# Sorting all 784 tiles of the first edge list by one-hot matmuls, in place of 448 by matmul and 336 by GpSimd scatters

## The chip, the cores and the metric

The kernel runs on one core of one Trainium2 chip. The metric is the device time of one launch in microseconds (us). TensorE (PE in the profile) does the matmuls, VectorE (DVE) and ScalarE (ACT) the elementwise work, GpSimd (POOL) issues the indirect DMAs, SyncE (SP) issues plain DMAs. Each engine runs its own program and they meet through semaphores.

## The reference, cut to what matters

A graph layer and a mixture of experts over 6250 nodes of 256 features. The part that the change touches is the mean over edges, done once for each direction of 100000 edges:

```python
src, dst = (edge_index[0], edge_index[1])
def _srgnn_conv(x, W, b, src, dst, num_nodes):
    xl = x @ W.T + b
    msgs = xl[src]
    agg = jax.ops.segment_sum(msgs, dst, num_segments=num_nodes)
    cnt = jax.ops.segment_sum(jnp.ones((src.shape[0],), x.dtype), dst, num_segments=num_nodes)
    return agg / jnp.maximum(cnt, 1.0)[:, None]
input_in = _srgnn_conv(hidden, W_in, b_in, src, dst, n)
input_out = _srgnn_conv(hidden, W_out, b_out, dst, src, n)
```

`hidden` is the layer-normed x. GRU gates follow, then a second layer norm, a router that picks two of six experts per node, and the experts. All of that is as it was.

## The kernel before, in words

The 100000 edges are padded to 784 tiles of 128 (`NS = 784`). For each direction d the kernel sorts the edges by the bucket of 128 nodes to which their receiver belongs (50 buckets, `NB`), gathers the senders' rows in that order from a table in DRAM (`split_rows`, normed rows as two halves in float16), and sums them per bucket by one-hot matmuls. The stages, in the order of time:

- **Positions of list 0** (`positions(0)` in the VectorE program). VectorE makes a one-hot mask of all edges for each bucket (L900), TensorE counts them (L1553) and later places them (L1580, L1581), and VectorE merges the places (L942). That gives each edge its slot in the sorted list: tile `slot_of` and row `row_of`; `payload` holds sender and receiver packed in an integer.
- **Positions of list 1** (`positions(1)`), the same work for the other direction. Between its groups VectorE runs `low_rows` (L873) ten times, which ends the table of normed rows that ScalarE (L584, L588) and SyncE (L503, L505) make at the same time.
- **Scatter of part of list 0.** GpSimd waits for `list_at_ready`, which VectorE gives once `positions(0)` is done, and issues one indirect DMA of 128 integers for each of the tiles 448 to 783 (L392, 336 of them) into a list in DRAM that SyncE zeroed before. SyncE waits for all of them (`scatter_landed`) and then reads the list into `raw_list` (L510).
- **Sort of the rest of list 0 by matmul.** For each of the tiles 0 to 447 (`SORTED_TILES = 448`), in groups of four, VectorE makes two one-hot payload tiles of 128 columns (`sort_step`, L974) and, for two tiles of the four, a slot staircase of 788 columns (L978); ScalarE makes the staircase of the other two (L614). TensorE adds four matmuls of 393 columns for each tile (L1600) into four PSUM banks that hold for each row the payload of all slots. 16 buffers rotate; `sort_used` gives them back. This loop begins after `positions(1)` is wholly merged, on all three engines.
- **Decode of list 0** (`decode(0)`). VectorE waits for `sort_summed` (TensorE's last sort product) and for `list_in` (the list from DRAM), takes differences of neighbouring slots in PSUM, adds `raw_list`, and makes `gather_row[0]`. Its first 96 tiles (`LEAD`) come first, so that GpSimd can begin.
- **Gathers and sums of direction 0.** GpSimd issues one indirect DMA for each of 782 tiles (L431) into a ring of 16 slots; TensorE sums them (L1674, L1675). In each step ("visit") of this stage the three engines also sort three tiles of list 1 by matmul.
- **Decode of list 1, gathers and sums of direction 1** (ring of 32 slots), together with the GRU gates and routing of each node pair, then the **experts**.

GpSimd's program is in this order, one thing behind the other: constants, scatters, the gathers of direction 0 (they wait for `table_stored`, `fold_done` and `decoded`), those of direction 1, the expert stage.

Of the kernel before, what the change touches and what calls it, by code (L numbers as in the profile page):

```python
# [16 lines left out]
I32 = mybir.dt.int32  # L17
U16 = mybir.dt.uint16
U32 = mybir.dt.uint32
ALU = mybir.AluOpType  # L20
# [3 lines left out]
P = 128  # L24
# [5 lines left out]
NS = 784  # L30
# [9 lines left out]
BATCHES = NS // BATCH  # L40
VISITS = BATCHES - 1 + NB
KEY = 256
SORTED_TILES = 448
TILES = -(-EDGES // P)
VISIT_TILES = 3
GROUP = 4
# [2 lines left out]
COUNT_GROUPS = -(-NB // GROUP)  # L49
PLACE_GROUPS = NB // 2  # L50
GROUPS = COUNT_GROUPS + PLACE_GROUPS
SORT_GROUPS = SORTED_TILES // GROUP
COUNT_LOW = (4, 6, 8, 10, 12)
PLACE_LOW = (1, 3, 5, 7, 9)
STEPS = NS + 4
ACT_TILES = (1, 3)
LIST = 2 * NS * P
SENTINEL = 8191
EPS = 1e-5
ROOT_SEED = 0x5F3759DF  # L60
# [25 lines left out]
assert MORE == NB - 3 and SORT_GROUPS % SETS == 0 and NB % 4 == 2  # L86


def gnn_moe_program(nc, x, edges, w, out, table, lists, means, routed):
    ctx = ExitStack()  # L90
    with ctx:
        def sb(name, shape, dt):
# [2 lines left out]
        def sem(name):  # L95
            return ctx.enter_context(nc.semaphore(name))
# [8 lines left out]
        zeros16 = sb("zeros16", [P, 512], F16)  # L105
# [27 lines left out]
        def twin_sb(name, shape):  # L133
# [28 lines left out]
        iota_half = carve("live", [STEPS], F16)  # L162
        position = carve("sort", [NS], F32)
        slot_of, row_of, pay_hi, pay_lo = [[carve(user, [NS]) for user in ("sort", "live")] for _ in range(4)]
        list_at = carve("sort", [NS], I32)
        payload = carve("sort", [2, NS], I32)
        raw_list = list_at
        late = at["live"]
        step_gap = carve("live", [NS])
        first_slot = sb("first_slot", [P, 2], F32)  # L170
# [127 lines left out]

        names = ("consts const_step spread_ready edges_in ln_mean ln_stats rows_scaled h_ready hi_ready split_ready table_stored "
                 "dve_step onehot_ready onehot_used slots16_ready slot_prefix_ready base_ready "  # L300
                 "list_at_ready list_zeroed list_in  merged sort_ready sort_used sort_summed column_ready half_ready receivers_ready "
                 "decoded  turn owners_marked owners_summed rows_landed slot_done "
                 "node_onehot_used key_ready node_onehot_ready bucket_done inv_ready hi_mean_ready "
                 "inv_step evac_done fold_in fold_zero small_in fold_summed bias_folded fold_done experts_in x_used "
# [8 lines left out]
        spill_landed = [sem(f"spill_landed{i}") for i in range(2)]  # L313
        x_landed = [sem(f"x_landed{i}") for i in range(2)]
        S = {n: sem(n) for n in names}
        scatter_landed = sem("scatter_landed")
        ring_landed = [[sem(f"ring_landed{d}_{i}") for i in range(ring_slots[d] // BATCH)] for d in range(2)]
        store_landed = [sem(f"store_landed{i}") for i in range(2)]
        rows_in = [[sem(f"rows_in{i}_{k}") for k in range(STREAMS)] for i in range(2)]
# [20 lines left out]
        def _(pool):  # L340
            g = nc.gpsimd
# [43 lines left out]
            g.affine_select(out=spread_base[:], in_=spread_base[:], compare_op=ALU.not_equal, fill=1.0,  # L385
                            base=-HALF, pattern=[[-1, NB]], channel_multiplier=1).then_inc(S["spread_ready"], 1)

            pool.wait_ge(S["list_zeroed"], 12 * 16)
            pool.wait_ge(S["list_at_ready"], 1)

            for t_ in range(SORTED_TILES, NS):
                g.indirect_dma_start(  # L392
                    out=lists[0][:], out_offset=bass.IndirectOffsetOnAxis(ap=list_at[:, t_:t_ + 1], axis=0),
                    in_=payload[:, 0, t_:t_ + 1], in_offset=None,
                ).then_inc(scatter_landed, 16)

            def route_constants():
                c = S["route_consts"]
                g.memset(ones_square, 1.0).then_inc(c, 1)
# [22 lines left out]
            for d in range(2):  # L422
                pool.wait_ge(S["decoded"], 2 * d + 1)
                for i in range(TILES):
# [13 lines left out]
            g.iota(part_lane, [[P, LIST_PARTS], [-1, 2]], base=0, channel_multiplier=1,  # L438
                   allow_small_or_imprecise_dtypes=True).then_inc(S["trash_ready"], 1)
            pool.wait_ge(S["iters_ready"], 1)  # L440
            pool.wait_ge(S["xn_landed"], (NB // 2 + 1) * 16)
            pool.wait_ge(S["coef_landed"], (NB // 2 + 1) * 16)
            pool.wait_ge(S["out_landed"], (NB // 2 + 1) * 16)
# [28 lines left out]
        @block.sync  # L472
        def _(sp):
            sp.dma_start(key, edges).then_inc(S["edges_in"], 16)
            x_b = x[0:NP, :].rearrange("(s t p) d -> s p t d", t=LB, p=P)
            table_b = table.rearrange("(s t p) d -> s p t d", t=LB, p=P)
            for k in range(2):
                sp.dma_start(ln_x[k], x_b[k]).then_inc(ln_in[k], 16)
            sp.wait_ge(S["consts"], N_CONSTS)
            entries = lists[0].rearrange("(p n) o -> p (n o)", p=P)[:, 0:NS]  # L480
            for q in range(4):
                sp.dma_start(entries[:, q * (NS // 4):(q + 1) * (NS // 4)],
                             zeros16[:, 0:NS // 2].bitcast(I32)).then_inc(S["list_zeroed"], 16)

            for q in range(2):
                sp.dma_start(means[NP + q * P:NP + q * P + P, :], zeros16[:].bitcast(F32)
                             ).then_inc(S["list_zeroed"], 16)
                sp.dma_start(out[NP + q * P:NP + q * P + P, :], zeros16[:].bitcast(F32)
                             ).then_inc(S["list_zeroed"], 16)
                sp.dma_start(routed[NP + q * P:NP + q * P + P, 0:D], zeros16[:].bitcast(F32)  # L490
                             ).then_inc(S["list_zeroed"], 16)
                sp.dma_start(routed[NP + q * P:NP + q * P + P, D:ROW], zeros16[:, 0:2 * (ROW - D)].bitcast(F32)
                             ).then_inc(S["list_zeroed"], 16)
            for s_ in range(2, LN_GROUPS):
                sp.wait_ge(S["ln_stats"], s_ - 1)
                sp.dma_start(ln_x[s_ % 2], x_b[s_]).then_inc(ln_in[s_ % 2], 16)
            for k in range(2):
                sp.wait_ge(S["ln_stats"], LN_GROUPS - 1 + k)
                sp.dma_start(ln_x[k], x_b[k]).then_inc(ln_in[k], 16)
            for s_ in range(LN_GROUPS):  # L500
                if s_ + 2 < LN_GROUPS:
                    sp.wait_ge(S["h_ready"], s_ + 1)
                    sp.dma_start(ln_x[s_ % 2], x_b[s_ + 2]).then_inc(ln_in[s_ % 2], 16)  # L503
                sp.wait_ge(S["split_ready"], s_ + 1)
                sp.dma_start(table_b[s_], ln_split[s_ % 2]).then_inc(store_landed[s_ % 2], 16)  # L505
                sp.wait_ge(store_landed[s_ % 2], (s_ // 2 + 1) * 16)
                sp.sem_inc(S["table_stored"], 1)

            sp.wait_ge(scatter_landed, (NS - SORTED_TILES) * 16)
            sp.dma_start(raw_list, entries).then_inc(S["list_in"], 16)  # L510
            sp.wait_ge(S["list_in"], 16)

            sp.wait_ge(S["decoded"], 2)
            sp.dma_start(r_w1, w["r_w1"].rearrange("(c p) n -> p c n", p=P)).then_inc(S["experts_in"], 16)
            sp.dma_start(e_b3.rearrange("p e d -> p (e d)"), w["e_b3"].to_broadcast([P, NE * D])).then_inc(S["experts_in"], 16)
            for n, name in enumerate(("e_w1", "e_w2", "e_w3")):
                sp.dma_start(e_w[n].rearrange("p e c m -> p (e c) m"), w[name].rearrange("e (c p) n -> p (e c) n", p=P)
                             ).then_inc(S["experts_in"], 16)
            for d in range(2):
                parts = ring_slots[d] // BATCH  # L520

                def landed(r, k, tiles=BATCH):
                    sp.wait_ge(ring_landed[d][k], r * (16 * BATCH) + 16 * tiles)
                    sp.sem_inc(S["rows_landed"], 1)

                whole = (BATCHES - 1) // parts
                with sp.Fori(0, whole) as r:
                    for k in range(parts):
                        landed(r, k)
                for k in range(BATCHES - 1 - whole * parts):  # L530
                    landed(whole, k)
                landed(whole, (BATCHES - 1) % parts, TILES - (BATCHES - 1) * BATCH)
# [308 lines left out]
        def _(v):  # L841
            e = nc.vector
            steps = [0]

            def step(ins):
                steps[0] += 1
                ins.then_inc(S["dve_step"], 1)
                v.wait_ge(S["dve_step"], steps[0])
# [27 lines left out]
            def positions(d):  # L876
# [80 lines left out]
                step(e.tensor_copy(s0, position))  # L957
                e.tensor_single_scalar(s1, s0, 7, ALU.arith_shift_right)
                step(e.tensor_single_scalar(s2, s0, P - 1, ALU.bitwise_and))
                if d == 0:  # L960
                    e.scalar_tensor_tensor(out=list_at, in0=s2, scalar=float(2 * NS), in1=s1,
                                           op0=ALU.mult, op1=ALU.add).then_inc(S["list_at_ready"], 1)
                    v.wait_ge(S["list_at_ready"], 1)
                e.tensor_copy(slot_of[d], s1)
                step(e.tensor_copy(row_of[d], s2))  # L965

# [32 lines left out]
            def decode(d):  # L999
# [10 lines left out]
                                     ALU.is_ge))  # L1010
                v.sem_inc(S["owners_marked"], 1)
                v.wait_ge(S["sort_summed"], d + 1)
                if d == 0:
                    v.wait_ge(S["list_in"], 16)

                def each(parts, make):
                    for h, a_, b_ in parts:
# [10 lines left out]
                for n_, parts in enumerate((((0, 0, LEAD),), ((0, LEAD, HS), (1, 0, HS)))):  # L1028
                    cols = slice(n_ * LEAD, NS if n_ else LEAD)
                    difference(parts, s0, sort_lo, 0.5)  # L1030
                    if d == 0:
                        step(e.tensor_tensor(s0[:, cols], s0[:, cols], raw_list[:, cols], ALU.add))
                    difference(parts, s2, sort_hi, 1024.0)
                    step(e.tensor_tensor(s1[:, cols], s2[:, cols], s0[:, cols], ALU.add))
                    e.tensor_single_scalar(gather_row[d][:, cols], s1[:, cols], 8, ALU.arith_shift_right  # L1035
                                           ).then_inc(S["decoded"], 1)
# [478 lines left out]
        def _(pe):  # L1515
            t = nc.tensor
# [112 lines left out]
                ins.then_inc(S["owners_summed"], 1)  # L1629

            def sort_tile(t, i, at_):
                pe.wait_ge(S["sort_ready"], t + (SORTED_TILES + 1))
                if i == 1:
                    pe.wait_ge(S["column_ready"], at_ + (SORT_GROUPS * len(ACT_TILES) + 1))
                buf = at_ * GROUP % SORT_BUFS + i
# [331 lines left out]
```

## Time and profile before

| what | us |
|---|---|
| median of 3 runs of the kernel before | 3089.86 |
| lowest and highest of them | 3088.94, 3093.74 |
| span of the profiled execution (first to last instruction) | 4434.5 |

The profiled execution is 1344.6 us longer than the median of the timed ones. Its own time is its span; the page shows nothing around it. The profile shows one execution, with busy time per engine and line, and for each idle time which event ended it. "Remote" means that the releaser is an event that the profile can't tie to an instruction, "issue" that the engine waited for nothing that the profile shows. Start times are in us from the first instruction.

### The profile page before, as it was taken

To read this page: it belongs to the slowest core of one execution; us is meant where nothing else is said; L and a number is where in the kernel's file an instruction comes from. 1 tells how busy PE (TensorE), PEld (TensorE's weight loads), DVE (VectorE), ACT (ScalarE), POOL (GpSimd) and SP (SyncE) were. 2 spreads that over 40 slices of the span, in tenths; PEclk is the share of its full clock that TensorE was granted. 3 is DMA by queue.
4 is the path that set the end of the run, shared out by engine and by line. 5 is a ranking of instruction groups with operands and counts; after the bars stand their busy time and mean duration, and the time that the engine had idled before them with its cause. 6 is when DMAs were issued, how large, how long until landed. Compare 5 with 4: busy or idle time off the path is not lost. (4 is left out here: it accounts for less than half of the span.)

```text
span 4434.5 us, 68226 instructions
## 1 busy us (share of the span) xinstructions
PE 2745.1 (62%) x14312; PEld 1616.8 (36%) x14313; DVE 2093.1 (47%) x6910; ACT 908.1 (20%) x1572; POOL 2164.5 (49%) x2165
## 2 busy tenths in 40 slices
PE   5211159977777777777764555555555555566896
PEld 2100025533333333333322333333333333345775
DVE  8201179975565556655552333443333433354221
ACT  4100026631112111111110010110111101112443
POOL 0777700035665555655645444444444444433786
PEclk9655589988888888888877777777777777787998
DMA  3100000022222222222222222222222222212444
GB/s 116 30 24 24 18 16 0 0 95 80 86 81 82 78 79 81 79 83 81 84 72 83 77 82 72 74 79 74 83 72 76 75 75 82 71 60 45 80 80 61
DMA packets 178175, 298.24 MB, mean 67 GB/s; under 512 B 51779, under 2 KB 123460, under 8 KB 178118
## 3 DMA queue, kind: packets, MB, share of 16 engines
q0 software_dynamic: 106560, 234.06, 19.8%
q10 hardware_dynamic: 44790, 35.90, 2.6%
q1 hardware_dynamic: 26768, 27.70, 2.0%
q14 instruction: 43, 0.35, 0.0%
q8 instruction: 14, 0.23, 0.0%
HBM read 255.56 MB, written 41.94 MB: 67 GB/s over the span
## 5 line engine op out<-in xcount | busy, mean ns | idle before, releaser
L431 POOL DMA_INDIRECT ring<-split_rows,live x782 | 791.5, 1012 | 923.4 <-DVE live L1035 381.8
L431 POOL DMA_INDIRECT over<-split_rows,gather_row x782 | 747.5, 956 | 933.0 <-PE bank L1674 681.5
L1600 PE MATMUL bank<-over,over 128*128 (+1 forms) x4920 | 1008.9, 354 | 143.1 <-issue 123.6
L1600 PEld LDWEIGHTS bank<-over,over 128*128 (+1 forms) x4920 | 485.9, 102 | 597.7 <-issue 351.9
L974 DVE TENSOR_SCALAR over<-iota_cols,live,live 128x128 f16 x1564 | 411.4, 319 | 119.9 <-issue 113.1
L392 POOL DMA_INDIRECT list<-sort,sort x336 | 332.7, 990 | 218.3 <-issue 111.0
L1674 PE MATMUL bank<-ring,dense 128*128 x980 | 329.5, 430 | 126.7 <-issue 100.1
L1714 PE MATMUL bank<-dense,dense 128*128 128x512 f32 (+1 forms) x600 | 262.0, 437 | 184.5 <-DVE dense L1183 174.1
L1675 PE MATMUL bank<-ones_col,dense 128*128 128x1 f16 x1960 | 334.9, 171 | 2.7 <-issue 2.5
L1674 PE MATMUL bank<-over,dense 128*128 x980 | 277.7, 386 | 94.5 <-issue 77.8
L614 ACT ACTIVATE over<-live,live 128x788 f16 x245 | 221.6, 945 | 492.2 <-remote 271.7
L606 ACT ACTIVATE hi_mean<-bank,inv_count 128x256 f32<-128x256 f32 x100 | 47.4, 474 | 1331.4 <-DVE inv_count L1097 586.9
L1733 PE MATMUL bank<-ident,mean_b 128*128 128x128 f32 x100 | 30.4, 400 | 432.5 <-DVE mean_b L1171 345.3
L1161 DVE TENSOR_SCALAR inv_count<-bank 128x1 f32<-128x1 f32 x50 | 7.9, 158 | 586.9 <-remote 536.7
L614 ACT ACTIVATE over<-live,sort 128x788 f16<-128x788 f16 x224 | 200.6, 944 | 200.7 <-DVE sort L942 102.9
L1715 PE MATMUL bank<-w_gate_low,dense 128*128 128x512 f32 (+1 forms) x600 | 239.7, 400 | 0.0
L978 DVE TENSOR_SCALAR over<-iota_cols,live 128x788 f16 x537 | 230.1, 428 | 19.3 <-issue 18.6
L1716 PE MATMUL bank<-dense,dense 128*128 128x512 f32 (+1 forms) x600 | 238.0, 397 | 0.0
L1070 DVE TENSOR_TENSOR dense<-live,node_key 128x512 f32 x245 | 168.9, 689 | 138.6 <-issue 51.1
L974 DVE TENSOR_SCALAR over<-iota_cols,sort,sort 128x128 f16<-128x128 f16 x896 | 227.1, 308 | 13.9 <-DVE live L965 0.5
L1714 PEld LDWEIGHTS bank<-dense,dense 128*128 128x128 f32 x600 | 146.2, 244 | 217.7 <-DVE dense L1183 180.0
L1889 PE MATMUL bank<-over,over 128*128 128x256 f32 x864 | 204.8, 401 | 29.7 <-issue 27.3
(304 smaller groups left out, 3927.7 us busy)
## 6 DMA issues: line engine op xcount, KB each, us to landing
norm<-in_x SPq DMA_DIRECT2D x20, 640.0 KB
ring<-split_rows,live POOLq DMA_INDIRECT x782
over<-split_rows,gather_row POOLq DMA_INDIRECT x782
split_rows<-over SPq DMA_DIRECT2D x10, 640.0 KB
in_edge_means<-dense ACTq DMA_DIRECT2D x50, 128.0 KB
dense<-in_x ACTq DMA_DIRECT2D x50, 128.0 KB
dense<-in_edge_means ACTq DMA_DIRECT2D x50, 128.0 KB
out<-dense ACTq DMA_DIRECT2D x25, 256.0 KB
```

The costliest lines, as they stand in the source:

```text
L392: g.indirect_dma_start(out=lists[0][:], out_offset=bass.IndirectOffsetOnAxis(ap=list_at[:, t_:t_ + 1], axis=0), in_=payload[:, 0, t_:t_ + ...
L431: g.indirect_dma_start(out=rings[d][:, i % ring_slots[d], :], out_offset=None, in_=table[:], in_offset=bass.IndirectOffsetOnAxis(ap=gather ...
L614: a.activation(out_, iota_half, ACT.Sign, scale=-1.0, bias=slot_of[d][:, bass.ds(t, 1)]).then_inc(S["column_ready"], 1)
L974: ins = e.tensor_scalar(rows_(half), iota_cols[:, 0:P], row_of[d][:, bass.ds(t, 1)], pay[:, bass.ds(t, 1)], ALU.is_equal, ALU.mult)
L978: ins = e.tensor_scalar(slots, iota_cols[:], slot_of[d][:, bass.ds(t, 1)], 2.0, ALU.is_le, ALU.mult)
L1600: ins = t.matmul(bank[h][:, 0:HS + 1], rows_(half), slots(h), start=False, stop=False, skip_group_check=True)
L1674: summed = t.matmul(sums[k][:, :], oh, rows, start=False, stop=False, skip_group_check=True)
L1675: ins = t.matmul(counts[k][:, 0:1], oh, ones_col[:], start=False, stop=False, skip_group_check=True)
L1714: t.matmul(o, a_hi, b_hi, start=first, stop=False, skip_group_check=True)
L1715: t.matmul(o, a_hi, b_lo, start=False, stop=False, skip_group_check=True)
L1716: return t.matmul(o, a_lo, b_hi, start=False, stop=last, skip_group_check=True)
L1889: ins = t.matmul(stream_bank[k][:, m * 2 * P:(m + 1) * 2 * P], w_stage[:, k, n_, c, m * P:m * P + P], right[:, k, c, :], start=(c == 0), s ...
```

## The change

The constant `SORTED_TILES` goes and the sort loop runs over all 784 tiles (196 groups of four in place of 112, 49 turns of the loop in place of 28). The GpSimd scatters, the list in DRAM, its zeroing by SyncE, its read, the wait for it and the addition of `raw_list` in decode are gone. The zeroing of the pads that other stages need stays, with a semaphore of its own name.

```diff
-SORTED_TILES = 448
-SORT_GROUPS = SORTED_TILES // GROUP
+SORT_GROUPS = NS // GROUP
...
-            pool.wait_ge(S["list_zeroed"], 12 * 16)
-            pool.wait_ge(S["list_at_ready"], 1)
-
-            for t_ in range(SORTED_TILES, NS):
-                g.indirect_dma_start(
-                    out=lists[0][:], out_offset=bass.IndirectOffsetOnAxis(ap=list_at[:, t_:t_ + 1], axis=0),
-                    in_=payload[:, 0, t_:t_ + 1], in_offset=None,
-                ).then_inc(scatter_landed, 16)
-
...
             pool.wait_ge(S["iters_ready"], 1)
+            pool.wait_ge(S["pads_zeroed"], 8 * 16)
...
-            entries = lists[0].rearrange("(p n) o -> p (n o)", p=P)[:, 0:NS]
-            for q in range(4):
-                sp.dma_start(entries[:, q * (NS // 4):(q + 1) * (NS // 4)],
-                             zeros16[:, 0:NS // 2].bitcast(I32)).then_inc(S["list_zeroed"], 16)
...
-            sp.wait_ge(scatter_landed, (NS - SORTED_TILES) * 16)
-            sp.dma_start(raw_list, entries).then_inc(S["list_in"], 16)
-            sp.wait_ge(S["list_in"], 16)
...
-                if d == 0:
-                    e.scalar_tensor_tensor(out=list_at, in0=s2, scalar=float(2 * NS), in1=s1,
-                                           op0=ALU.mult, op1=ALU.add).then_inc(S["list_at_ready"], 1)
-                    v.wait_ge(S["list_at_ready"], 1)
...
-                if d == 0:
-                    v.wait_ge(S["list_in"], 16)
...
-                    if d == 0:
-                        step(e.tensor_tensor(s0[:, cols], s0[:, cols], raw_list[:, cols], ALU.add))
...
-                pe.wait_ge(S["sort_ready"], t + (SORTED_TILES + 1))
+                pe.wait_ge(S["sort_ready"], t + (NS + 1))
```

GpSimd's instructions between its constants and the second direction's gathers, before; `spread_base` is the last constant, `list` the list in DRAM, `ring` and `over` the two gather rings:

```order
L385 AFFINE_SELECT spread_base<-spread_base 128x50
L392 DMA list<-sort_79,sort_78 200704x1 x336
L431 DMA ring<-split_rows,live_82 128x512 x782
L431 DMA over_95<-split_rows,gather_row 128x512 x16
L399 MEMSET dense_127 128x128
```

The same place after the change (line numbers are those of the changed file):

```order
L380 AFFINE_SELECT spread_base<-spread_base 128x50
L417 DMA ring<-split_rows,live_81 128x512 x782
L417 DMA over_94<-split_rows,gather_row 128x512 x16
L385 MEMSET dense_126 128x128
```

Nothing stands between the constants and the first gather any more; the gathers keep their order and number.

SyncE's instructions around the read of the list, before; `split_rows` is the table of normed rows, `in_r_w` and `in_e_b` are weights of the router and the experts:

```order
L505 DMA split_rows<-over_93 128x5x512
L505 DMA split_rows<-over_94 128x5x512
L510 DMA sort_78<-list 128x784
L514 DMA dense_97<-in_r_w 128x2x128
L515 DMA dense_98<-in_e_b 128x1536
```

And after:

```order
L487 DMA split_rows<-over_92 128x5x512
L487 DMA split_rows<-over_93 128x5x512
L492 DMA dense_96<-in_r_w 128x2x128
L493 DMA dense_97<-in_e_b 128x1536
```

The read of the list is gone; the weights still wait for `decoded`, so they don't move ahead of the sort.

## Rows read from the trace of the kernel before

**Rows 1.** The page's first line.
```profile
span 4434.5 us, 68226 instructions
```
**Rows 2.** Busy time by stretches: stretch, length, busy us (instructions) by engine, PE clock, DMA, GB/s.
```profile
126.00:557.00 431.00, 57.28 (x182) 22.59 (x180) 58.52 (x113) 41.14 (x68) 322.79 (x327) 0.53 0.10 25
...
583.00:633.00 50.00, 25.91 (x124) 11.97 (x124) 46.90 (x68) 2.97 (x4) 0.00 (x0) 0.91 0.07 22
633.00:937.00 304.00, 303.24 (x1792) 174.50 (x1792) 283.72 (x1123) 197.67 (x221) 0.00 (x0) 0.99 0.00 0
937.00:2302.00 1365.00, 1013.63 (x5252) 462.62 (x5250) 800.85 (x2630) 250.12 (x297) 791.55 (x782) 0.85 0.28 84
2302.00:3956.00 1654.00, 891.14 (x4788) 592.42 (x4788) 640.85 (x2322) 182.12 (x377) 749.57 (x796) 0.77 0.25 77
3956.00:4434.00 478.00, 377.54 (x1820) 315.28 (x1820) 143.38 (x434) 180.44 (x401) 284.31 (x218) 0.89 0.38 64
```
**Rows 3.** The list's DMAs: durations in ns min/median/max, first and last start; time to landing.
```profile
L392 POOL DMA_INDIRECT list<-sort,sort x336: 954/962/2474, 114.7 to 557.4; - x168
...
DMA to landing us min/median/max: 3.0/10.5/10.7
```
**Rows 4.** Waits between 126 and 583: engine and line, releaser, us in total, times, longest.
```profile
DVE over L900 <- remote: 168.5, 9, 21.0
...
DVE sort L942 <- remote: 163.1, 9, 19.5
```
**Rows 5.** Timeline of VectorE: start, us, instruction [idle before <- releaser]. Positions of list 0.
```profile
13.34 2.76 DVE L900 TENSOR_SCALAR over<-sort,sort 128x784 f16<-128x784 f16 x8
...
43.26 2.10 DVE L942 COPY_PREDICATED sort<-over,bank 128x784 f32<-128x784 uint16 x2 [1.22 <-PE bank L1581]
...
111.13 0.57 DVE L957 CAST sort<-sort 128x784 int32<-128x784 f32 x1
```
**Rows 6.** Timeline of TensorE, positions of list 1: one group of counts.
```profile
161.38 2.79 PE L1553 MATMUL bank<-over,sort 128*128 128x392 f16 x8 [15.64 <-DVE over L900]
```
**Rows 7.** Timeline of VectorE, positions of list 1.
```profile
125.74 1.43 DVE L900 TENSOR_SCALAR over<-sort,sort 128x784 f16<-128x784 f16 x4
...
182.98 1.61 DVE L900 TENSOR_SCALAR over<-sort,sort 128x784 f16<-128x784 f16 x4 [19.35 <-remote]
...
581.31 2.08 DVE L942 COPY_PREDICATED sort<-over,bank 128x784 f32<-128x784 uint16 x2 [16.02 <-remote]
...
585.59 2.08 DVE L942 COPY_PREDICATED sort<-over,bank 128x784 f32<-128x784 uint16 x2 [1.40 <-remote]
...
629.62 0.57 DVE L957 CAST sort<-sort 128x784 int32<-128x784 f32 x1
```
**Rows 8.** VectorE's instructions of L873, as rows 3.
```profile
L873 DVE TENSOR_TENSOR over<-over,over x10: 1473/1488/1493, 162.2 to 587.7; 128x1280 f16<-128x1280 f32 x10
```
**Rows 9.** Timeline of TensorE, the sort by matmul.
```profile
633.76 303.48 PE L1600 MATMUL bank<-over,over 128*128 128x393 f16 x1792 [3.28 <-DVE over L978]
```
**Rows 10.** Groups between 633 and 937: count, busy us, mean ns, idle before.
```profile
L974 DVE TENSOR_SCALAR over<-iota_cols,sort,sort 128x128 f16<-128x128 f16 x896 | 227.1, 308 | 13.9 <-DVE live L965 0.5 <-issue 0.5
L614 ACT ACTIVATE over<-live,sort 128x788 f16<-128x788 f16 x221 | 198.1, 944 | 97.8 <-PE bank L1600 97.8
```
**Rows 11.** Timeline around the read of the list and decode.
```profile
592.60 0.33 SPq L510 DMA_DIRECT2D sort<-list  x1
...
937.37 0.26 DVE L1022 TENSOR_SCALAR live<-bank 128x96 f32<-128x96 f32 x1 [7.25 <-PEq L1642]
...
940.15 0.98 POOL L431 DMA_INDIRECT ring<-split_rows,live  x1 [381.80 <-DVE live L1035]
```
**Rows 12.** GpSimd's gathers, and what its idle time before them waited for (us, times).
```profile
L431 POOL DMA_INDIRECT ring<-split_rows,live x782: 941/949/5225, 940.2 to 2272.4; - x196
L431 POOL DMA_INDIRECT over<-split_rows,gather_row x782: 941/949/1472, 2302.1 to 3954.4; - x196
...
  PE bank L1674: 947.7, 125
  issue: 416.8, 1367
...
  remote: 81.4, 70
```
**Rows 13.** The costliest groups of the page: mean duration of the first direction's gathers.
```profile
L431 POOL DMA_INDIRECT ring<-split_rows,live x782 | 791.5, 1012 | 923.4 <-DVE live L1035 381.8
```

More of the change, by code:

```diff
@@ L56 @@
 ACT_TILES = (1, 3)
-LIST = 2 * NS * P
 SENTINEL = 8191
@@ L86, with gnn_moe_program @@
 assert MORE == NB - 3 and SORT_GROUPS % SETS == 0 and NB % 4 == 2
-def gnn_moe_program(nc, x, edges, w, out, table, lists, means, routed):
+def gnn_moe_program(nc, x, edges, w, out, table, means, routed):
     ctx = ExitStack()
@@ L164, in gnn_moe_program @@
         slot_of, row_of, pay_hi, pay_lo = [[carve(user, [NS]) for user in ("sort", "live")] for _ in range(4)]
-        list_at = carve("sort", [NS], I32)
         payload = carve("sort", [2, NS], I32)
-        raw_list = list_at
         late = at["live"]
@@ L300, in gnn_moe_program @@
                  "dve_step onehot_ready onehot_used slots16_ready slot_prefix_ready base_ready "
-                 "list_at_ready list_zeroed list_in  merged sort_ready sort_used sort_summed column_ready half_ready receivers_ready "
+                 "pads_zeroed merged sort_ready sort_used sort_summed column_ready half_ready receivers_ready "
                  "decoded  turn owners_marked owners_summed rows_landed slot_done "
@@ L315, in gnn_moe_program @@
         S = {n: sem(n) for n in names}
-        scatter_landed = sem("scatter_landed")
         ring_landed = [[sem(f"ring_landed{d}_{i}") for i in range(ring_slots[d] // BATCH)] for d in range(2)]
@@ L479, in _ @@
             sp.wait_ge(S["consts"], N_CONSTS)
-            entries = lists[0].rearrange("(p n) o -> p (n o)", p=P)[:, 0:NS]
-            for q in range(4):
-                sp.dma_start(entries[:, q * (NS // 4):(q + 1) * (NS // 4)],
-                             zeros16[:, 0:NS // 2].bitcast(I32)).then_inc(S["list_zeroed"], 16)
             for q in range(2):
                 sp.dma_start(means[NP + q * P:NP + q * P + P, :], zeros16[:].bitcast(F32)
-                             ).then_inc(S["list_zeroed"], 16)
+                             ).then_inc(S["pads_zeroed"], 16)
                 sp.dma_start(out[NP + q * P:NP + q * P + P, :], zeros16[:].bitcast(F32)
-                             ).then_inc(S["list_zeroed"], 16)
+                             ).then_inc(S["pads_zeroed"], 16)
                 sp.dma_start(routed[NP + q * P:NP + q * P + P, 0:D], zeros16[:].bitcast(F32)
-                             ).then_inc(S["list_zeroed"], 16)
+                             ).then_inc(S["pads_zeroed"], 16)
                 sp.dma_start(routed[NP + q * P:NP + q * P + P, D:ROW], zeros16[:, 0:2 * (ROW - D)].bitcast(F32)
-                             ).then_inc(S["list_zeroed"], 16)
+                             ).then_inc(S["pads_zeroed"], 16)
             for s_ in range(2, LN_GROUPS):
@@ L1960 @@
     table = nc.dram_tensor("split_rows", (NP, 2 * D), F16, kind="Internal").ap()
-    lists = [nc.dram_tensor(f"list_{d}", (LIST, 1), I32, kind="Internal").ap() for d in range(2)]
     routed = nc.dram_tensor("routed_rows", (NP + 2 * P, ROW), F32, kind="Internal").ap()
     means = nc.dram_tensor("in_edge_means", (NP + 2 * P, D), F32, kind="Internal").ap()
-    gnn_moe_program(nc, aps["in_x"], aps["in_edges"], {n[3:]: ap for n, ap in aps.items()}, out, table, lists, means, routed)
+    gnn_moe_program(nc, aps["in_x"], aps["in_edges"], {n[3:]: ap for n, ap in aps.items()}, out, table, means, routed)
     r = _run(nc, [arrays], core_ids=[0])
```

## The prediction

> **What bounds the kernel now.** I read the page's first line first, because it doesn't fit the timed runs: the profiled span is 4434.5 us [rows 1], the median 3089.9, so 1344.6 us of the profile are not in a timed run. Before costing anything I must say which waits these are, since the change works where the profile is strangest.
>
> Then the stretches [rows 2]. From 126 to 557 VectorE is busy 58.5 us of 431 and TensorE 57.3, while GpSimd issues scatters. The list of waits says why [rows 4]: VectorE stood 168.5 us before its masks (9 times) and 163.1 us before its merges (9 times), 19 to 21 us each, on "remote" events. The timeline shows one such wait. TensorE's count group starts at 161.38 and takes 2.79, so it is over at 164.2 [rows 6]; VectorE's next mask needs only TensorE's counts and starts at 182.98 [rows 7]. The signal of a finished matmul arrives 19 us late. In positions(0), with no DMA of GpSimd about, the same wait is 1.22 us [rows 5], and once the scatters are through it falls from 16.02 to 1.40 between two neighbouring merges at 581 and 585 [rows 7]. So late signals go with GpSimd's running DMAs.
>
> Are they in a timed run too? Take GpSimd as the bound of everything behind decode. A gather takes 0.949 us, and the gap behind it is 416.8 / 1367 = 0.305 [rows 12]: 1.254 us each, 1961 us for 1564. Between the two lists of gathers lie 2302.1 - 2272.4 = 29.7 us, and behind the last one 4434.5 - 3954.4 = 480 [rows 1, 12]. Together 2471 us, without a single wait for a ring slot. The timed run has 3089.9, so its first gather starts at about 619 us or sooner, not at 940 as in the profile [rows 11]. From the other side: GpSimd's waits for TensorE and for remote events among the gathers are 947.7 + 81.4 = 1029 us [rows 12]; take these out of the span, and then let the first gather start at the 588 derived below in place of 940 (352 us): 4434.5 - 1029 - 352 = 3053, which misses the median by 37. I therefore take the late signals to be the profiled execution's own, and rebuild the time before decode without them.
>
> **Before, without late signals.** Positions of list 0 take 111.13 - 13.34 = 97.8 us from first mask to cast [rows 5]. Those of list 1 begin at 125.74 [rows 7] and have ten low_rows of 1.49 more [rows 8]: 125.7 + 97.8 + 14.9 = 238.4. From the cast at 629.62 to the first sort product at 633.76 are 4.1 us [rows 7, 9], so sorting starts at 242.5. It is TensorE's: 303.5 us for 448 tiles [rows 9], 0.677 each, with TensorE busy 303.2 of 304 at clock 0.99 (that is 2.4 GHz), VectorE 283.7 and ScalarE 197.7 [rows 2]; 97.8 us of ScalarE's idle time waits for TensorE [rows 10]. The sort ends at 546. The scatters run beside it: 336 from 114.7 to 557.4, landing up to 10.7 us later [rows 3], so 568. In this rebuilt order some 240 of them overlap the busy sort; the nearest rows are gathers beside the same VectorE masks, mean 1.012 us against a median of 0.949 [rows 12, 13], 0.063 x 240 = 15 more. The read of the list costs about the landing minimum of 3 [rows 3], SyncE is free by then, and decode takes 940.15 - 937.37 = 2.8 to the first gather [rows 11]. First gather: 568 + 15 + 3 + 3 = 588 to 589. The scatter chain ends last, some 40 us behind the sort.
>
> **The change part by part.**
> - Removed: 336 scatters, the read of the list, the wait `list_in`. They leave the path; what is late next is the sort.
> - Added: 336 tiles for the sort, at 0.677 us: +227.6 us, all on TensorE's path, since nothing else bounds that loop and all three engines begin it only after positions(1). VectorE has 283.7/448 = 0.633 us of work a tile and ScalarE less, so they stay under TensorE. Twenty-one more turns of the loop cost nothing seen: the 303.5 us have 28 turns and no gap in them.
> - SyncE's four zeroing DMAs, VectorE's `list_at` and the two additions of `raw_list`: seven small instructions of 784 columns or fewer, about 1 us each by the like of rows 5 and 8. Only `list_at` and the first addition lie on VectorE's way to the first gather, so they are worth 2 us at most, and I cost them at nothing.
> - The wait `pads_zeroed` on GpSimd stands before the expert stage, for DMAs that SyncE issued ahead of the layer norm, some 4 ms earlier in the profile. Nothing, since only the expert stage's gathers are queued behind it.
> - GpSimd is idle from its constants to the first gather. No work can move into that hole: gathers need the decoded list, and the weights still wait for `decoded`.
>
> After: 242.5 + 303.5 + 227.6 = 773.6, then about 3.2 from TensorE's end to the first gather [rows 9, 11]: 777. Everything behind is the same work, so the difference is 777 - 588 = +189 us, and 3089.9 + 189 = 3279.
>
> **Bounds.** The most is the whole 227.6 (if positions(1) takes so long that the sort ended last before too), 3317. The least within this theory: the budget above lets the first gather of before start at up to 619, or near 640 if some of the last 480 us is late signals too, which gives +137 to +158, 3227.
>
> **Rivals.**
> 1. *The late signals are in timed runs too (faster).* Then positions(1) crawls beside the scatters as in the profile, and taking the scatters away frees it: the first gather moves from 940 to 777, -163 us, 2927. For it: the waits are real events of an execution, and every one lies beside GpSimd's DMAs. Against it: it puts 2150 us behind the first gather, where the gathers' own spacing needs 2471; the spacing would have to be 1.05 us in place of 1.254. It decides where the timed run's first gather comes later than 777.
> 2. *Scatters are slowed by VectorE.* If masks keep GpSimd from its work, the scatter chain before ended later than I think, and its removal is worth more. Scatters start every (557.4 - 114.7) / 335 = 1.32 us [rows 3], so 97 are through by 242; with none at all during the sort, the other 239 need 315 us behind 546, landing, read and decode 17 more, the first gather is at about 878, and the change gains 101: 2989. It turns to a gain when scatters beside the sort start only every 2.2 us (242 + 239 x 2.2 + 17 = 785). For it: single gathers of up to 5.2 us [rows 12]. Against: the mean beside masks is 1.012 and VectorE was busy 59% there [rows 2, 13]. A partial form (one every 1.9 us, first gather near 713) gives 3154.
> 3. *The sort runs slower when it is longer or starts from a colder engine.* At the gather stage's clock of 0.85 [rows 2] 531 us of sorting would be 94 longer; before, the same clock would end the sort 54 us later, at 600, some 15 us behind the scatters: 94 - 15 more than forecast, 3358.
>
> Behind rival 2 stands the Trainium skill, SBUF — State Buffer, section "SBUF: two separate sides": while VectorE runs an operation in a two-port mode, GpSimd can't write DMA descriptors. Taken literally it gives rival 2's 2989; the 1.012 against 0.949 says that most descriptors get through between the masks.
>
> **Chances.** My forecast 0.76, within 3227 to 3317. Rival 1 0.12, rival 2 0.08 (half of it its partial form, slower still), rival 3 0.04. So slower 0.84, faster 0.14, within 0.2% (6 us, about what a measurement of this kernel can tell from no change) 0.02. A range of 3190 to 3325 holds the forecast and part of rivals 2 and 3.
>
> **What the changed kernel's profile would show.** No 19 us waits before VectorE's masks and merges of positions(1); its cast (629.6 before) at about 238; the sort's products in one block of 531 us, from 242 to 774; GpSimd's first gather at 777. The profiled span would then *fall*, by about 163 us to 4270, while the timed runs get slower: the two disagree in sign, and that is the test of my reading. A timed run that falls with the span means that late signals are no artefact. A sort above 0.69 us a tile, or a cast later than 260, would break single terms.

## The result, and the profile after

| | us |
|---|---|
| changed kernel, median of 4 runs | 3301.34 (3296.85 to 3312.28) |
| kernel before, median of 4 runs on the same chip | 3089.40 |
| ratio | 1.067, 95% interval 1.0637 to 1.0704 |
| forecast | 3279, range 3190 to 3325 |

The change costs 212 us by the medians; the interval of the ratio is 197 to 217 us. The page of the changed kernel begins with its span and with the busy times by engine:

```profile
span 3299.6 us, 73549 instructions
...
PE 2704.0 (82%) x15656; PEld 1651.1 (50%) x15657; DVE 2271.3 (69%) x7747; ACT 1061.6 (32%) x1740; POOL 1850.7 (56%) x1829
```

This span is the timed 3301 within 2 us, where that of before was 4434.5 [rows 1]. So this profile can be read at face value, and the first thing to ask of every comparison with the first profile of before is whether a difference is the change or that profile. Busy time by stretches of the changed kernel (columns as in rows 2):

```profile
126.00:242.00 116.00, 68.61 (x312) 31.40 (x310) 103.34 (x178) 41.17 (x68) 0.00 (x0) 0.85 0.32 102
...
250.00:780.00 530.00, 527.45 (x3135) 304.04 (x3133) 497.37 (x1962) 345.78 (x386) 0.64 (x1) 1.00 0.00 0
780.00:1850.00 1070.00, 856.78 (x5284) 432.59 (x5284) 773.71 (x2638) 253.25 (x302) 808.37 (x815) 0.97 0.38 110
1850.00:2900.00 1050.00, 847.09 (x5058) 564.83 (x5058) 694.15 (x2573) 192.12 (x395) 752.66 (x766) 0.93 0.41 120
```

For 530 us TensorE does nothing but the sort (527.45 busy, clock 1.00, its 2.4 GHz level), GpSimd has nothing to do until the first gather, and the DMA engines are idle (share 0.00). The timeline of the changed kernel gives the marks that answer to [rows 7, 9, 11]: the cast that ends positions(1), the sort's products, decode, the first gather.

```profile
244.03 0.57 DVE L935 CAST sort<-sort 128x784 int32<-128x784 f32 x1
...
248.16 528.47 PE L1570 MATMUL bank<-over,over 128*128 128x393 f16 x3136 [2.72 <-DVE over L952]
...
776.76 0.26 DVE L994 TENSOR_SCALAR live<-bank 128x96 f32<-128x96 f32 x1 [7.26 <-PEq L1612]
...
779.36 1.15 POOL L417 DMA_INDIRECT ring<-split_rows,live  x1 [772.07 <-DVE live L1005]
```

And GpSimd's gathers with what its idle time before them waited for, which answer to [rows 12]:

```profile
L417 POOL DMA_INDIRECT ring<-split_rows,live x782: 942/946/5240, 779.4 to 1804.0; - x196
L417 POOL DMA_INDIRECT over<-split_rows,gather_row x782: 940/946/1481, 1823.0 to 2831.8; - x196
...
  issue: 467.5, 1535
...
  PE bank L1644: 8.2, 27
```

GpSimd waited 8.2 us for ring slots in place of the 947.7 of rows 12: behind the first gather GpSimd is the bound, from 779 to 2832, and whatever delays the first gather delays the end.

### The profile page after: what moved, and what is told of

The parts are those of the page before. It is cut to its first block and busy times, and to the rows that moved or that the text cites. A ratio compares the mean times of both kernels' runs of the same rounds, so it can differ in the third digit from the quotient of the medians.

```text
span 3299.6 us, 73549 instructions
## 1 busy us (share of the span) xinstructions
PE 2704.0 (82%) x15656; PEld 1651.1 (50%) x15657; DVE 2271.3 (69%) x7747; ACT 1061.6 (32%) x1740; POOL 1850.7 (56%) x1829
## 5 line engine op out<-in xcount | busy, mean ns | idle before, releaser
L1570 PE MATMUL bank<-over,over 128*128 128x393 f16 (+1 forms) x6264 | 1111.7, 331 | 10.0 <-DVE over L952 4.9
L1570 PEld LDWEIGHTS bank<-over,over 128*128 128x128 f16 (+1 forms) x6264 | 602.9, 97 | 451.7 <-issue 121.6
L592 ACT ACTIVATE over<-live,sort 128x788 f16<-128x788 f16 x392 | 351.4, 944 | 219.6 <-PE bank L1570 172.1
L948 DVE TENSOR_SCALAR over<-iota_cols,sort,sort 128x128 f16<-128x128 f16 x1568 | 398.3, 308 | 25.6 <-issue 1.1
L1644 PE MATMUL bank<-ring,dense 128*128 x980 | 276.3, 383 | 121.1 <-issue 74.5
L1644 PEld LDWEIGHTS bank<-over,dense 128*128 x980 | 97.9, 100 | 317.4 <-issue 233.7
L1644 PEld LDWEIGHTS bank<-ring,dense 128*128 x980 | 95.2, 97 | 304.8 <-issue 218.6
L1684 PE MATMUL bank<-dense,dense 128*128 128x512 f32 (+1 forms) x600 | 231.7, 386 | 0.0
L446 POOL DMA_INDIRECT out<-over,dense x108 | 175.0, 1620 | 76.9 <-issue 52.8
L1686 PE MATMUL bank<-dense,dense 128*128 128x512 f32 (+1 forms) x600 | 213.6, 356 | 0.0
L1859 PEld LDWEIGHTS bank<-over,over 128*128 128x128 f32 x864 | 175.0, 204 | 60.3 <-issue 33.9
```

The source lines that it names most:

```text
L446: g.indirect_dma_start(out=out[:], out_offset=bass.IndirectOffsetOnAxis(ap=token[:, 2 * i + h:2 * i + h + 1], axis=0), in_=result[:, i % S ...
L592: a.activation(out_, iota_half, ACT.Sign, scale=-1.0, bias=slot_of[d][:, bass.ds(t, 1)]).then_inc(S["column_ready"], 1)
L948: ins = e.tensor_scalar(rows_(half), iota_cols[:, 0:P], row_of[d][:, bass.ds(t, 1)], pay[:, bass.ds(t, 1)], ALU.is_equal, ALU.mult)
L1570: ins = t.matmul(bank[h][:, 0:HS + 1], rows_(half), slots(h), start=False, stop=False, skip_group_check=True)
L1644: summed = t.matmul(sums[k][:, :], oh, rows, start=False, stop=False, skip_group_check=True)
L1684: t.matmul(o, a_hi, b_hi, start=first, stop=False, skip_group_check=True)
```

## The experiments

Eight runs in two sets; the kernels of a set ran on one chip together with the kernel before (3101.97 and 3103.33 us there).

### e1: the kernel before, profiled again

No edit.

> The kernel before, unchanged, profiled once more. The 19 us late signals of its first profile are either tied to scatters and gathers of GpSimd (theory A: they come back, span again near 4430, first gather near 940) or to that one execution (theory B: they are gone, span within 5 us of the timed 3089). Under B the first gather starts at 567 to 570: the timed difference to the changed kernel is 212 us and that one's first gather is at 779.4. The scatter chain, at 1.26 to 1.32 us each, gives 568 plus 3 for the read plus 3 for decode, 570 to 588; the sort alone gives 244 + 4 + 303.5 + 3 = 555.

Measured: 3102.5 us (one run), and a span of 3100.6. The first page line, GpSimd's scatters, its gathers, and the cast in this second profile of before:

```profile
span 3100.6 us, 68226 instructions
...
L392 POOL DMA_INDIRECT list<-sort,sort x336: 954/962/1916, 115.9 to 566.8; - x168
...
L431 POOL DMA_INDIRECT ring<-split_rows,live x782: 942/948/5239, 574.9 to 1602.4; - x196
...
L957 DVE CAST sort<-sort x2: 568/568/568, 112.4 to 247.5; 128x784 int32<-128x784 f32 x2
```

And all of VectorE's waits between 126 and 248 us, to be held against the 168.5 and 163.1 us of [rows 4]:

```profile
DVE over L873 <- ACT over L588: 7.8, 4, 3.2
DVE over L900 <- PE bank L1553: 1.6, 1, 1.6
DVE sort L942 <- PE bank L1581: 1.2, 1, 1.2
DVE sort L920 <- PE bank L1569: 0.5, 1, 0.5
```

Theory B, though with a first gather at 574.9 where 567 to 570 was expected. With the same program and the same scatters beside it, positions(1) runs through and ends at 247.5, not 629.6. The 19 us late signals belong to the one execution that was profiled first. The scatters start every (566.8 - 115.9) / 335 = 1.346 us. What ends last before decode reads:

```profile
251.82 302.89 PE L1600 MATMUL bank<-over,over 128*128 128x393 f16 x1792 [3.45 <-DVE over L978]
```
```profile
566.83 0.96 POOL L392 DMA_INDIRECT list<-sort,sort  x1 [0.30 <-issue]
568.99 0.33 SPq L510 DMA_DIRECT2D sort<-list  x1
572.09 0.26 DVE L1022 TENSOR_SCALAR live<-bank 128x96 f32<-128x96 f32 x1 [24.50 <-DMA sort<-list]
...
574.88 0.98 POOL L431 DMA_INDIRECT ring<-split_rows,live  x1 [7.09 <-DVE live L1035]
```

The sort's last product starts at 554.4; decode waited 24.5 us on VectorE and was let go by the list's read, 17 us after TensorE was through. The scatter chain did end last, by 17 us where the prediction had some 40.

### e2: 448 tiles sorted, no scatter and no list

```diff
-            for t_ in range(SORTED_TILES, NS):
-                g.indirect_dma_start(
...
-            sp.dma_start(raw_list, entries).then_inc(S["list_in"], 16)
...
-                if d == 0:
-                    v.wait_ge(S["list_in"], 16)
```

Tiles 448 to 783 of list 0 are left out of the result.

> The kernel before with its sort of 448 tiles, but no scatter, no list and no wait for it: tiles 448 to 783 of list 0 are left out of the result. If scatters ended last before (my theory), this is faster by the 12 to 33 us by which they came behind the sort: 3056 to 3077. If the sort ended last (rival: the scatters were hidden), 3089 within 5. If scatters also slow VectorE and TensorE beside them, it is faster by more, and the sort's product block gets shorter than 303 us.

Measured: ratio 1.0303 (1.0256 to 1.035), 3196 us: outside all three. The total can't be used. The left-out slots all hold index 0, so some 43000 row fetches (336 tiles of 128, over two fifths of direction 0) go to one row of the table; between 548 and 1621 us the DMA engines' share rises to 0.65 from e1's 0.38, GpSimd waits 116.9 us for TensorE, and the gathers of direction 0 take 1124 us in place of 1028. What I wanted to know stands ahead of that, in GpSimd's timeline:

```profile
554.41 1.15 POOL L425 DMA_INDIRECT ring<-split_rows,live  x1 [547.11 <-DVE live L1022]
```

The sort alone lets the first gather go at 554.4 (555 worked out in the expectation of e1), the list at 574.9: the scatters cost the kernel before 20.5 us. That the fetches of one row slow each other is the likely reason of the rest; no run with other indices tested it.

### e3 and e4: 384 and 624 tiles sorted

```diff
-SORTED_TILES = 448
+SORTED_TILES = 384
```

(624 in e4; the result is whole in both.)

> Before with 384 tiles sorted by matmul and 400 scattered. Scatter chain last: 64 scatters more at 1.27 to 1.32 us, +81 to +84 us, 3172. Sort last: 64 x 0.677 = 43 us faster, 3046. The slope also prices one scatter in a timed run.

Measured: ratio 1.0259 (1.0213 to 1.0304), +80 us; first gather at 655.6, 80.7 after that of e1. Sixty-four fewer tiles for TensorE made the kernel slower, so the scatter chain is last there, and VectorE's wait says so:

```profile
652.78 0.26 DVE L1022 TENSOR_SCALAR live<-bank 128x96 f32<-128x96 f32 x1 [149.83 <-DMA sort<-list]
```

Eighty microseconds for 64 scatters is 1.26 each. The scatters now outlast the sort by 137 us, and those behind it have nothing beside them: 111 between 504 and 646 us in e3 are 1.28 each, where 219 between 252 and 546 in e1, beside the sort, are 1.34 each. (Alone they start 1.26 or 1.27 us apart, with one gap of 3.97 in that stretch; beside the sort long runs alternate between 1.26 and 1.42.) The slope of 1.26 is below both because a shorter sort also moves some scatters from the dear kind to the cheap one.

> Before with 624 tiles sorted and 160 scattered. Both theories have the sort last here: first gather at 244 + 4 + 624 x 0.677 + 3 = 674, 105 us before that of the changed kernel's 779, so 3301 - 108 = 3193. A time per tile other than 0.677, or a cost of the scatters beside the sort, shows as a distance from 3193.

Measured: ratio 1.0311 (1.0265 to 1.0357), 3200.4 us, first gather at 673.9 where 674 was expected. The 3193 of the expectation was counted from the first chip's 3301; against the kernel before on its own chip e4 takes 98.4 us more, and its first gather comes 99.0 us later. Its gathers of direction 0:

```profile
L431 POOL DMA_INDIRECT ring<-split_rows,live x782: 942/949/5231, 673.9 to 1702.7; - x196
```

From here on each tile costs TensorE's price: the sort's products take 421.5 us in e4, and with 160 tiles more the changed kernel's take 107.0 us longer, 0.67 each. Its first gather is 105.5 us later, because its sort also began 1.4 us sooner.

### e5: the changed kernel again

No edit.

> The changed kernel unchanged, timed again beside the kernel before on one chip. The first gather moved from 574.9 us (kernel before, second profile) to 779.4, 204.5 us, and the spans differ by 199.0; the first timing differed by 211.9. Theory A, all of the loss is the later first gather: ratio 1.064 to 1.067, +199 to +205 us. Theory B, something behind the first gather lost some 8 us more: +212, ratio 1.0686, and the time from the first gather to the end longer than the 2525.7 of before.

Measured: ratio 1.065 (1.062 to 1.068), 3306.6 us, that is +203 us on 3103.33. First gather at 781.2, sort block 529.99 us. Theory A: 204.5 us on 3102 is a ratio of 1.066, inside both intervals (1.062 to 1.068 here, 1.0637 to 1.0704 in the first timing), and behind the first gather the changed kernel's 3299.6 - 779.4 = 2520 us are not longer than e1's 2526. The same holds in every run but e2: from first gather to end are 2514 to 2528 us in the changed kernel, in e1 and in e3 to e8 (2636 in e2). So the first gather sets the end. The extra 8 us of the first timing are within its interval.

### e6: 464 tiles sorted

```diff
-SORTED_TILES = 448
+SORTED_TILES = 464
```

> Before with 464 tiles sorted and 320 scattered, near the balance that the rows give: scatters one every 1.346 us from 115.9, last landed at about 548, list read by 551; sort 251.8 + 464 x 0.676 = 565.5, first gather 568.8. That is 6.1 us before the 574.9 of the kernel before, ratio 0.998. If the read of the list or a scatter costs otherwise than I read it, the first gather lies elsewhere than at 569.

Measured: ratio 0.9972 (0.9949 to 0.9995), 3095.2 against 3103.3; first gather at 568.8, as worked out. The list is read at 548.79, while the sort still runs, and the sort lets decode go:

```profile
252.27 313.59 PE L1600 MATMUL bank<-over,over 128*128 128x393 f16 x1856 [3.46 <-DVE over L978]
```
```profile
548.79 0.33 SPq L510 DMA_DIRECT2D sort<-list  x1
...
568.78 0.98 POOL L431 DMA_INDIRECT ring<-split_rows,live  x1 [21.20 <-DVE live L1035]
```

This version beats the kernel before by 0.3% only, with an interval that ends just below 1; the first gather 6.1 us sooner is the firmer sign. Now the sort ends last, 14 us after the list is in. The loop goes in steps of 16 tiles, so a balance between 448 and 464 is not to be had without another loop.

### e7: all tiles sorted, scatters kept beside them

```diff
-SORT_GROUPS = SORTED_TILES // GROUP
+SORT_GROUPS = NS // GROUP
...
-                    if d == 0:
-                        step(e.tensor_tensor(s0[:, cols], s0[:, cols], raw_list[:, cols], ALU.add))
```

> All 784 tiles sorted, and the 336 scatters, the read of the list and the wait for it kept, without the addition of what they bring; the result is whole. Mere presence of the scatters beside positions(1) and the sort: theory A (they cost the other engines only some 3.6 us, the delay of the cast from 244.0 to 247.5): first gather at 783, time 3 to 5 us over the changed kernel. Rival: they slow the masks and so the sort; then the product block is longer than 528.5 us.

Measured: ratio 1.0686 (1.0649 to 1.0722), 3315.6 us; cast at 245.2, first gather at 780.7, and the products:

```profile
249.74 528.36 PE L1598 MATMUL bank<-over,over 128*128 128x393 f16 x3136 [3.37 <-DVE over L978]
```

The block is as long as without scatters (528.47 and 529.99), though the scatters run beside its first 316 us, so they don't slow the sort; the cast came 0.9 to 1.2 us later than in the changed kernel's two profiles, and 3.2 to 3.5 us later in e1. That this is the scatters' doing isn't shown: e2 has none, and its cast is at 244.7, 0.5 us before e7's. The first gather lies where e5 has it, not at the 783 of theory A. Whether the 9 us between the medians of e7 and e5 are anything the overlapping intervals leave open.

### e8: two matmuls a tile in place of four

```diff
-            def sort_products(rows_, slots):
-                for bank, half in ((sort_hi, 0), (sort_lo, 1)):
+            def sort_products(rows_, slots, halves=((sort_hi, 0), (sort_lo, 1))):
+                for bank, half in halves:
...
-                                            lambda h: slot_step[:, k, h * HS:h * HS + HS + 1])
+                                            lambda h: slot_step[:, k, h * HS:h * HS + HS + 1], ((sort_hi, 0),))
```

> The changed kernel with two matmuls for each tile in the sort of list 0 in place of four (the low halves of the payload are left out, so other rows are gathered). If TensorE bounds the sort as I said, VectorE is next at 0.633 us a tile: product block 784 x 0.633 = 496 us, first gather at 747, 32 us earlier. If VectorE or ScalarE already bounds it, the block stays at 528. Two matmuls alone would need 0.337 a tile, 264 us.

Other rows are gathered, so the result is not whole. Measured: 3261.8 us (one run, 45 us under e5), first gather at 731.9, 47.5 us earlier than in the changed kernel, more than the 32 expected. From 252 to 735 us, busy time by engine and VectorE's masks:

```profile
252.00:735.00 483.00, 395.95 (x1560) 88.57 (x1560) 482.54 (x1960) 343.78 (x384) 2.50 (x3) 1.00 0.00 0
```
```profile
L948 DVE TENSOR_SCALAR over<-iota_cols,sort,sort 128x128 f16<-128x128 f16 x1554 | 398.2, 356 | 0.0
```

TensorE did bound the sort. With half its products VectorE is busy 482.5 us of 483 and sets the pace: the products run from 248.3 to 729.0, (729.0 - 248.3) / 784 = 0.61 us a tile. I had taken 0.633 from busy time, which sums durations that overlap by the tails of neighbouring instructions. So less TensorE work buys at most 0.06 us a tile here.

## Why the prediction was right

**Which waits of the profile are real.** This was the step on which the sign hung, and it held. A profile whose span was 1344.6 us over the timed runs was accounted for by GpSimd's waits for late signals; the floor of 2471 us from the gathers' spacing said that a timed run's first gather lies before about 619 us. It lies at 574.9 (e1). The floor was 55 us low (2526 in e1), because it priced a gather by its median duration: the gathers of e1 start 1.32 us apart in direction 0 and 1.30 in direction 1, where I had 1.254. Rival 1 (2927, faster) falls with it.

**How I explained them was half wrong.** I tied the late signals to GpSimd's DMAs and took them for something that profiled executions have. e1 has the same scatters and gathers, is profiled, and has none. Even in the first profile the tie was loose: the last scatter starts at 557.4 [rows 3], and the wait of 16.02 us that ends at 581.31 [rows 7] begins 7 us after it. That it was TensorE's signal that came late is my reading of a wait marked "remote"; no run shows it. My test "the span falls by 163 us while the time rises" failed in its number: the span fell by 1135. It is not a mark of the change either; it compares one odd execution with an ordinary one. What makes an execution odd stays open: neither the changed kernel's profile nor those of the eight runs repeated it.

**The terms of the sum.** With the measured value of e1 (before) or the changed kernel (after):

| term | forecast | measured |
|---|---|---|
| cast of positions(1) | 238 | 247.5 before, 244.0 after |
| sort, us per tile | 0.677 | 0.676 before, 0.674 after |
| first gather before | 588 | 574.9 |
| first gather after | 777 | 779.4 |
| difference | 189 | 204.5 |
| timed difference | 189 | 212 (1.0637 to 1.0704), 203 in e5 |

The mechanism was right: scatters off the path, the sort last, everything behind it shifted. What was mis-sized is the first gather of before, 13 us too late, and two terms did it. The larger is the "landing up to 10.7 us" of the last scatter. That row [rows 3] stands under the list as a tile, and holds the DMAs that SyncE issued for it: four zeroings, and the read at 3.0. Scatters are not in it. The last scatter's instruction ends at 567.8 and SyncE issues the read at 568.99, so it landed within 1.2 us: from the last scatter's start to the read are 2.2 us, not 10.7. The second is contention. The last scatter starts at 566.8 against 557.4, 9.4 us later, of which 1.2 are a later first scatter and 8.2 contention, where I had 15; the spacing of 1.32 that I started from already held some, since scatters alone go at 1.28. Behind TensorE's sort the 777 came closer than its parts: the cast 5.6 us later than I had it and a sort 2.6 us shorter partly cancel, which is luck.

Positions(1) ended 6 to 9 us later than its parts of positions(0) plus ten low_rows gave: VectorE waited 7.8 us in e1, 7.2 in the changed kernel, for ScalarE's rows before L873, a term that I left out. It falls on both kernels' sort, but before it was hidden behind the scatters and after it is not, which is why it counts in full for the loss.

**Rivals 2 and 3.** Scatters beside VectorE's masks start every 1.34 us against 1.28 alone, so 0.06 each, the size of my 0.063, and no lockout for the length of the sort, which would have given 2989 us. The Trainium skill, SBUF — State Buffer, section "SBUF: two separate sides", has GpSimd locked out of writing descriptors while an operation of VectorE in a two-port mode runs, operation by operation. The trace does not show in which mode the masks ran; with masks of 0.3 and 0.4 us back to back the scatters got through. In the other direction e7 shows no cost to the sort: its block does not lengthen. The sort at full length ran at clock 1.00, so rival 3 did not come either.

## What to carry to other kernels

Hold the profile's span against the timed runs before pricing anything; where they differ, find a floor for the timed run from what the profile repeats steadily (here 1564 gathers), and profile the same program again before tying an odd wait to a cause. Work given to an idle engine is worth what it takes off the engine that ends last, until its own chain ends last: here one tile costs TensorE 0.67 us and GpSimd 1.34, and the balance is where both chains end together, between the 448 of e1 (the scatters last) and the 464 of e6 (the sort last) out of 784. A landing time that a view gives for a tile is that of the DMAs which it could follow; ask which issues it counts.

## What the runs showed of the hardware that I had not expected

In one profiled execution VectorE's waits on TensorE mostly lasted 16 to 21 us each in the stretches of GpSimd's indirect DMAs and shortly behind them, where another execution of the same program has 1 to 2 us, and the whole execution was 43% longer (4434.5 against 3100.6 us); mean granted clock fell with it to 0.808 from 0.941. In e2, where over two fifths of the fetches of direction 0 should go to one row, the DMA engines were busy 0.65 of the time where e1 has 0.38, at a lower rate (101 against 110 GB/s); this is one run, and the cause is not shown.

A scatter of 128 integers and a gather of 128 rows cost GpSimd the same: medians of 962 and 948 ns of instruction, and 0.30 us to the next (e1).
